# Means of many graph batches in two products, twelve buffers of masked maxima, a ring of three row pairs and a later clip of the rows

### Which function is being tuned?

```python
h = jnp.einsum('bnd,ade->bane', feat_in, W)
th = jnp.tanh(h)
attn_src = jnp.einsum('bane,aeo->bano', th, w_src)
attn_dst = jnp.einsum('bane,aeo->bano', th, w_dst)
attn = attn_src + jnp.swapaxes(attn_dst, 2, 3)
attn = jnp.where(attn >= 0, attn, LEAKY_ALPHA * attn)
attn = jnp.where(mask, jnp.float32(-999.0), attn)
attn = jax.nn.softmax(attn, axis=-1)
feat_out = jnp.einsum('banm,bame->bane', attn, h) + b
...
feat_out = jax.nn.elu(feat_out)
gate = jax.nn.sigmoid(feat_in @ H_w.T + H_b)
return gate * feat_out + (1.0 - gate) * feat_in
```

### What was edited?

The column sums of all batches are kept, and the mean products are done twice in all: for batches 0 and 1 together and for batches 2 to 15 together, with one stationary column for each batch, in place of one product a slot with the column sum repeated 128 times. The means are stored in two transfers. The masked maxima get twelve buffers in place of eight; the ring of spread rows has three head pairs in place of four. VectorE's clip of the rows goes from behind the fifth pair's maxima to the middle of the sixth pair's, and ScalarE's exponentials of the rows go from the fifth to the sixth pair. The bias rows' staging tile now lies in the maxima's buffers. Left out of the diff are the credits and declarations of the semaphores and waits that follow from them.

```diff
--- before.py
+++ after.py
@@ -33,7 +33,9 @@
 KT = D // P
 GH, GE = 12, 32
 PAIRS = GH // 2
-G_RING = 4
+G_RING = 3
+PROBS = 12
+MEANS = ((0, 2), (2, NBATCH))
 AH, AE = 6, 64
 APAIRS = AH // 2
 EPS = 1e-5
...
@@ -501,25 +503,25 @@
         wsd = sb("wsd", [P, KT, P])
         ones_r = sb("ones_r", [P, P], F32R)
         hb_rows = sb("hb_rows", [P, D], F32R)
-        hb32 = sb("hb32", [P, D])
         adjT = [sb(f"adjT{i}", [P, NT, N], BF16) for i in range(2)]
         deg = sb("deg", [P, NT])
         stats = sb("stats", [P, NT, 6])
         mv = sb("mv", [P, NT, 2])
         rstd = sb("rstd", [P, NT])
         shift = sb("shift", [P, NT])
-        colsum = sb("colsum", [P, KT])
-        cs_hi, cs_lo = sb("cs_hi", [P, KT, P], F32R), sb("cs_lo", [P, KT, P], F32R)
+        colsum = sb("colsum", [P, KT, NBATCH])
+        cs_hi, cs_lo = sb("cs_hi", [P, KT, NBATCH], F32R), sb("cs_lo", [P, KT, NBATCH], F32R)
         gate = sb("gate", [P, NT, D])
         ext = sb("ext", [P, 8])
         qb = [sb(f"qb{i}", [P, NT, 44]) for i in range(2)]
         h2 = [sb(f"h2_{i}", [P, NT, GH, GE + 1]) for i in range(2)]
         hmean = sb("hmean", [P, D])
         g_all = sb("g_all", [P, 2 * G_RING, N])
-        prob = sb("prob", [P, 8, N])
+        prob = sb("prob", [P, PROBS, N])
 
         flat_prob = prob[:, :, :].rearrange("p a n -> p (a n)")
         stage = flat_prob[:, 0:2 * KT * D].rearrange("p (i k n) -> p i k n", i=2, k=KT)
+        hb32 = flat_prob[:, 2 * KT * D:(2 * KT + 1) * D]
         oT = [sb(f"oT{i}", [P, N]) for i in range(2)]
         lone = [sb(f"lone{i}", [P, NT]) for i in range(2)]
         dn = sb("dn", [P, NT, GH])
...
@@ -590,10 +590,11 @@
             + [(("thT", k), (thT_done, k + 1)) for k in range(KT)]
             + [(("adjT", t), (adjT_done, t + 1)) for t in range(NT)]
             + [(("rows", 0), (clip_done, 1), (qbrow_done, 2))]
+
+            + [(("gap", 0), (adjT_done, 3))]
             + [(("qbT", 0), (qb_done, 1))]
 
             + [(("z", t), (gate_done, t + 1)) for t in range(NT)]
-            + [(("hm", 0), (hm_done, 1))]
         )
         assert len(front_uses) % 3 == 0
         place = {use[0]: n for n, use in enumerate(front_uses)}
...
@@ -655,9 +656,12 @@
                 sp.wait_ge(gate_done.sem, gate_done.done(batch, NT))
                 sp.sem_inc(alone_sp, 1)
                 sp.dma_start(parts["gate"][batch.index, :, :, :], gate[:, :, :]).then_inc(gate_out.sem, 16)
-                sp.wait_ge(hm_done.sem, hm_done.done(batch, 1))
+
+            def store_mean(i):
+                first, last = MEANS[i]
+                sp.wait_ge(hm_done, i + 1)
                 sp.sem_inc(alone_sp, 1)
-                sp.dma_start(parts["hmean"][batch.index, :, :], hmean[0:1, :]).then_inc(hmean_out.sem, 16)
+                sp.dma_start(parts["hmean"][first:last, 0, :], hmean[0:last - first, :]).then_inc(hmean_out, 16)
 
             def store_raw(batch):
                 sp.wait_ge(final_done.sem, final_done.done(batch, 2))
...
@@ -736,6 +741,8 @@
                     store_g(front)
                     for pr in range(G_AHEAD):
                         spread_g(front, pr)
+                if at in (1, LAST):
+                    store_mean(0 if at == 1 else 1)
                 if at in (2, 9):
                     pre = FIRST if at == 2 else SECOND
                     stored_parts(pre)
...
@@ -836,19 +843,18 @@
 
                 act.wait_ge(z_ready.sem, z_ready.done(f, 0))
                 act.wait_ge(lo_done.sem, lo_done.done(f, 0))
-                act.wait_ge(cslo_done.sem, cslo_done.done(f, 0))
-                act.wait_ge(cshi_done.sem, cshi_done.done(f, 0))
                 for k in range(KT):
                     act.wait_ge(hT_ready.sem, hT_ready.done(f, k + 1))
                     act.activation(hT_hi[:, k], bank("hT", k)[:, :], ACT.Identity,
-                                   accum_out=colsum[:, k:k + 1]).then_inc(hi_done.sem, 1)
-
-            def front_colsum(f):
-
-                act.wait_ge(hi_done.sem, hi_done.done(f, KT))
-                act.wait_ge(hm_ready.sem, hm_ready.done(f, 0))
-                act.activation(cs_hi[:, :, :], colsum[:, :].unsqueeze(2).broadcast_to([P, KT, P]),
-                               ACT.Identity, scale=1.0 / N).then_inc(cshi_done.sem, 1)
+                                   accum_out=colsum[:, k, f.index:f.index + 1]).then_inc(hi_done.sem, 1)
+
+            def split_sums(i):
+                first, last = MEANS[i]
+                act.wait_ge(hi_done.sem, hi_done.done(Batch(0, last - 1), KT))
+                if i > 0:
+                    act.wait_ge(hm_ready, i)
+                act.activation(cs_hi[:, :, 0:last - first], colsum[:, :, first:last], ACT.Identity, scale=1.0 / N
+                               ).then_inc(cshi_done, 1)
 
             def front_h(f, *tiles):
                 act.wait_ge(thT_ready.sem, thT_ready.done(f, 0))
@@ -871,10 +877,12 @@
                     act.activation(gate[:, t], bank("z", t)[:, 0:D], ACT.Tanh, scale=0.5
                                    ).then_inc(gate_done.sem, 1)
 
-            def mean(f):
-                act.wait_ge(hmean_out.sem, hmean_out.done(f, 0))
-                act.wait_ge(hm_ready.sem, hm_ready.done(f, 1))
-                act.activation(hmean[:, :], bank("hm")[:, 0:D], ACT.Copy).then_inc(hm_done.sem, 1)
+            def mean(i):
+                rows = MEANS[i][1] - MEANS[i][0]
+                if i > 0:
+                    act.wait_ge(hmean_out, 16 * i)
+                act.wait_ge(hm_ready, i + 1)
+                act.activation(hmean[0:rows, :], bank("gap")[0:rows, 0:D], ACT.Copy).then_inc(hm_done, 1)
 
             def front_adjT(f):
                 act.wait_ge(prob_done.sem, prob_done.done(f, -GH * NT))
@@ -914,11 +922,13 @@
                                ACT.Copy).then_inc(raw_done.sem, 1)
 
 
-            front_before = [[(front_norm,)], [], [(front_h, 3), (front_colsum,)], [], [(front_rows,)], []]
+            front_before = [[(front_norm,)], [], [(front_h, 3)], [], [], [(front_rows,)]]
             front_after = [[(front_transposed,)], [(front_h, 0, 1), (front_cast,), (front_h, 2)],
                            [(front_thT,), (front_adjT,)], [], [], [(front_qb,)]]
 
             def lead(at, pr):
+                if (at, pr) in ((0, 5), (LAST - 1, 5)):
+                    split_sums(0 if at == 0 else 1)
                 if at in (3, 10) and pr == 0:
                     for t in range(NT):
                         lone_share(act, le, FIRST if at == 3 else SECOND, t)
@@ -947,8 +957,10 @@
                         gates(att)
                     if tail is not None and pr == 0:
                         turned(tail, PAIRS - 1)
-                    if att is not None and pr == 0:
-                        mean(att)
+                    if (at, pr) == (1, 5):
+                        mean(0)
+                    if (at, pr) == (LAST, 0):
+                        mean(1)
                     if f is not None:
                         for step, *args in front_before[pr]:
                             step(f, *args)
...
@@ -1024,13 +1036,18 @@
             def gates(f):
                 front_linear(f, "z", range(NT), hw_hi, hw_lo, z_ready)
 
-            def mean(f):
-
-                pe.wait_ge(cshi_done.sem, cshi_done.done(f, 1))
-                pe.wait_ge(cslo_done.sem, cslo_done.done(f, 1))
-                wait_bank(pe, f, "hm")
-                split_product(bank("hm")[:, 0:D], [(cs_hi[:, k], cs_lo[:, k], w_hi[:, k], w_lo[:, k])
-                                                   for k in range(KT)]).then_inc(hm_ready.sem, 1)
+            def mean(i):
+
+                rows = MEANS[i][1] - MEANS[i][0]
+                pe.wait_ge(cshi_done, i + 1)
+                pe.wait_ge(cslo_done, i + 1)
+                if i == 0:
+                    wait_bank(pe, Batch(0, 2), "gap")
+                else:
+                    pe.wait_ge(gate_done.sem, gate_done.done(Batch(0, LAST), 2))
+                split_product(bank("gap")[0:rows, 0:D],
+                              [(cs_hi[:, k, 0:rows], cs_lo[:, k, 0:rows], w_hi[:, k], w_lo[:, k])
+                               for k in range(KT)]).then_inc(hm_ready, 1)
 
             def front_thT(f):
                 for k in range(KT):
@@ -1078,11 +1095,13 @@
 
             def slot(att, f, tail, ahead):
                 if att is not None:
+                    if att.index == 2:
+                        pe.wait_ge(hm_done, 1)
                     gates(att)
                 if tail is not None:
                     turn(tail, PAIRS - 1)
-                if att is not None:
-                    mean(att)
+                if att is not None and att.index == LAST:
+                    mean(1)
                 for pr in range(PAIRS):
                     if att is not None:
                         if pr == 0:
@@ -1094,10 +1113,12 @@
                                 n = 8 * pr + 2 * m + a
```

(55 more changed lines are left out.)

### What did one profiled run look like?

How to read it: one execution, slowest core, us unless ns; L and a number is a source line. 1 busy time by engine, 2 the same in 40 slices (tenths; PEclk the granted TensorE clock), 3 DMA queues, 4 the chain that set the end, 5 groups by cost and what they waited for, 6 DMA issues and landing times.

```text
span 1897.1 us, 30015 instructions
## 1 busy us (share of the span) xinstructions
PE 1803.0 (95%) x9360; PEld 1180.0 (62%) x9360; DVE 1539.0 (81%) x2973; ACT 1104.7 (58%) x2488; POOL 535.7 (28%) x478
## 2 busy tenths in 40 slices
PE   4999999999999999978899999999999999999996
PEld 3555555555555555536567776777777767776774
DVE  3788899999998998867688878887888788878763
ACT  4444555454454544527576766776677667766652
POOL 0000011111111011005435543554355435543100
PEclk9999999999999999989999999999999999999999
DMA  3333534334353333323342343234323432343021
GB/s 91 123 140 140 194 140 141 140 140 157 140 205 119 130 142 126 131 95 115 116 138 75 121 150 131 81 120 151 126 86 119 153 115 92 124 153 95 23 65 63
DMA packets 110832, 232.79 MB, mean 123 GB/s; under 512 B 11650, under 2 KB 73620, under 8 KB 110676
## 3 DMA queue, kind: packets, MB, share of 16 engines
q1 hardware_dynamic: 93396, 205.31, 31.3%
q10 hardware_dynamic: 17280, 25.58, 4.9%
HBM read 154.32 MB, written 63.95 MB: 115 GB/s over the span
## 4 chain that ended last, share of the span: by engine, by line
PE 85%; DVE 5%; issue 4%; ACT 4%; DMA 2%; POOL 0%; ACTq 0%; SPq 0%; DVEq 0%; POOLq 0%
PE g_ps_o L1096 18%; PE a_ps_f L1605 16%; PE a_ps_o L1672 10%; PE g_ps_f L987 9%; PE a_ps_p L1659 9%; PE a_ps_m L1605 6%; PE a_ps_s L1648 4%; PE a_ps_s L1649 4%; DVE g_prob L1225 3%; PE g_ps_t L1069 3%; PE g_ps_f L1048 2%; DMA a_rdn_all<-rdn_rows_scratch 1%; PE a_ps_f L1612 1%; PE g_ps_f L995 1%; ACT g_thT L865 1%
## 5 line engine op out<-in xcount | busy, mean ns | idle before, releaser
L1225 DVE SCALAR_TENSOR_TENSOR g_prob<-g_g_all,g_qb,g_adjT 128x512 f32<-128x512 f32 x768 | 539.8, 774 | 61.5 <-PE g_ps_o L1096 60.3
L1096 PE MATMUL g_ps_o<-g_prob,g_h 128*33 128x512 f32 x1536 | 377.9, 605 | 8.7 <-DVE g_prob L1225 8.7
L1737 DVE CUSTOM_DVE_ANT_0 a_prob<-a_ps_s,a_mask 128x512 f32<-128x512 f32 x384 | 250.0, 688 | 154.6 <-PE a_ps_s L1649 153.1
L1542 ACT ACTIVATE a_prob<-a_prob,a_neg_max 128x512 f32<-128x512 f32 x384 | 274.5, 716 | 161.8 <-DVE a_neg_max L1737 159.8
L1096 PEld LDWEIGHTS g_ps_o<-g_prob,g_h 128*33 128x33 f32 x1536 | 89.1, 111 | 238.3 <-issue 157.5
L1672 PE MATMUL a_ps_o<-a_probT,a_v 128*64 128x512 f32 x768 | 207.0, 618 | 0.7 <-DVE a_context L1762 0.7
L1659 PE MATMUL a_ps_p<-a_ident,a_prob 128*128 128x128 f32 x1536 | 202.3, 274 | 0.7 <-ACT a_probT L1548 0.5
L1659 PEld LDWEIGHTS a_ps_p<-a_ident,a_prob 128*128 128x128 f32 x1536 | 179.2, 141 | 31.8 <-ACT a_probT L1548 4.4
L770 POOL TENSOR_TENSOR g_rstd<-g_mv,a_minus_half 128x4 f32<-128x4 f32 x16 | 19.3, 1205 | 631.4 <-DVE g_mv L1145 616.1
L398 ACT ACTIVATE a_half<-a_ps_f,a_b_cols 64x512 fp32r<-64x512 f32 x192 | 131.1, 683 | 91.4 <-PE a_ps_f L1605 86.6
L1648 PE MATMUL a_ps_s<-a_half,a_half 128*128 128x512 f32 x384 | 154.9, 404 | 10.0 <-DMA a_half<-a_half 6.3
(11 more groups left out here) (153 smaller groups left out, 3656.6 us busy)
## 6 DMA issues: line engine op xcount, KB each, us to landing
g_g_all<-g_rows_scratch SPq DMA_DIRECT2D x96, 512.0 KB, 5.9
raw_scratch<-g_raw SPq DMA_DIRECT2D x16, 794.0 KB, 3.5
a_raw<-raw_scratch SPq DMA_DIRECT2D x16, 794.0 KB, 6.2
g_xin<-x SPq DMA_DIRECT2D x16, 768.0 KB, 6.4
h_scratch<-g_h SPq DMA_DIRECT2D x16, 768.0 KB, 3.4
gate_scratch<-g_gate SPq DMA_DIRECT2D x16, 768.0 KB, 5.7
a_gate<-gate_scratch SPq DMA_DIRECT2D x16, 768.0 KB, 8.5
a_h<-h_scratch SPq DMA_DIRECT2D x16, 768.0 KB, 9.9
```

The costliest lines, as they stand in the source:

```text
L1096: pe.matmul(ps_o[pr % 2][64 * a:64 * a + GE + 1, :], h2[att.parity][:, m, h], prob[:, n % 8], start=m == 0, stop=m == NT - 1).then_inc(pro ...
L1225: dve.scalar_tensor_tensor(out=prob[:, n % 8], in0=g_all[:, g_slot(b, pr) + a], scalar=qb[p][:, m, h:h + 1], in1=adjT[p][:, m], op0=ALU.ma ...
L1542: act.activation(tile, tile, ACT.Exp, bias=neg_max[:, h, t:t + 1], scale=-1.0, accum_out=den[:, h, t:t + 1]).then_inc(exp_done.sem, 1)
L1737: dve.tensor_tensor_reduce(out=prob[:, prob_slot(b, g, t, a)], in0=ps_s[a][:, :], in1=mask[b.parity][:, t], scale=-1.0 / AE ** 0.5, scalar ...
```

### How long did it take before?

| what | value |
|---|---|
| time, median of 3 runs (lowest to highest) | 1899.35 us (1898.21 to 1902.37) |
| the profiled execution: its own time, its span | 1899.63 us, 1897.1 us |
| PE busy over the span | 1803.0 us (95%) |
| DVE busy | 1539.0 us (81%) |
| ACT busy | 1104.7 us (58%) |
| POOL busy | 535.7 us (28%) |
| stage 110 to 160 us (graph phase): PE, DVE, ACT busy of 50.00 us | 49.51, 43.25, 25.07 us |
| stage 660 to 710 us (graph phase): PE, DVE, ACT busy of 50.00 us | 48.86, 46.54, 24.97 us |

### What was expected?

It took TensorE as the graph phase's apparent bound, with the chain passing to VectorE each slot. 15 slots x (1.4 sixth pair + 0.1 mean - 0.5 late rows) = 15 us saved, giving 1884 us, range 1870 to 1900.

### Faster or slower?

New time over old: 1.0083, so slower.

The changed kernel takes 1914.45 us (median; 1914.23 to 1917.55) against 1898.78 us for the kernel before, measured beside it: a ratio of 1.0083, 95% interval 1.0066 to 1.0100. It is slower by about 16 us, where 15 us less were forecast. The profiled execution spans 1912.4 us.

The account below looks back on a forecast made before the run.

Parts of the forecast that it names:

- 0.5 us a slot for two effects together: Graph phase: allowance for rows landing late after the clip's later end and the fourth pair's rows waiting behind other transfers.
- The strongest other way: Next slot's first maxima: later rows hold them up 2 us a slot, time about 1908 us; chance of slower 0.13.
- The mean off the path: TensorE's nine mean matmuls, about 1.6 us a slot: removing them mostly lengthens its wait for h, gaining 0.1 us a slot.
- a wait for h of 22.9 us: TensorE waiting for h beside the chain through VectorE and ScalarE: 22.9 us in all, read as 1.4 us a slot.
- The sixth pair: VectorE paces TensorE's products there; twelve buffers and half the maxima before the clip save at most 1.4 us a slot, 21 us.

### Why was the prediction wrong?

**The cause.** The time went up because VectorE waits in thirteen slots of the graph phase for the spread rows of the fourth head pair, 4.9 to 6.8 us in each: its waits for rows are 81.5 us in all, where the kernel before had 1.1 us. VectorE then makes the sixth pair's masked maxima late, and TensorE's products that read them take 95.7 us over all slots in place of 79.9 us. With a ring of three pairs the fourth pair's rows can't be loaded at the head of the slot any more, and the program issues their spread behind the store of raw, the store of the gates and the loads of adj and x. The store of raw waits for a step that VectorE does just before the third pair's maxima, so in one slot (about 417 us) VectorE has 5.29 us of work left when the group of transfers starts, and the rows are there only 11.4 us after that. Moving that one spread ahead of those transfers, with nothing else altered, brought the changed kernel from 1914.45 to 1871.19 us, the wait for rows from 81.5 to 8.9 us and the sixth pair's products to 59.0 us. The ring of three put alone into the kernel before cost 22 us (ratio 1.0122, interval 1.0097 to 1.0147); there the wait for rows in part took the place of waits for buffers, which fell from 60.3 to 14.5 us.

**The step that failed.** The prediction took 0.5 us a slot for two effects together, the rows of the fourth pair behind other transfers and the later clip. It named the first, gave no working for the 0.5 us, and mis-sized it: by the run with the spread moved it costs 43 us, over 15 slots 2.9 us each. With 2.9 in the place of 0.5, the prediction's own sum gives 21 us more, where 16 were measured. The size could have been read from the trace before. Another load in the same place, the spread of the fifth and sixth pairs, was issued at 415.36 us, 4.4 us after VectorE began the third pair's maxima (VectorE and SyncE, kernel before):

```profile
...
411.00 5.29 DVE L1225 SCALAR_TENSOR_TENSOR g_prob<-g_g_all,g_qb,g_adjT 128x512 f32<-128x512 f32 x8
...
415.36 1.18 SPq L679 DMA_DIRECT2D g_g_all<-g_rows_scratch  x2
...
```

Those maxima take 5.3 us. A spread took 5.9 us in the median to land, and the one issued at 415.36 took 7.8 us. That would leave VectorE 5 to 7 us short (4.4 + 5.9 - 5.3, or with 7.8), and the wait came out at 4.9 to 6.8 us. VectorE had hardly any room for it: before the change it was busy 43 to 47 us of every 50 in the graph phase, so 3 to 7 us were spare. It then paced the sixth pair's products (in that slot 8.2 us from first to last, where one slot before took 4.94).

The Trainium skill's page "DMA: Bandwidth & Descriptors" says under "Queues, rings and completion order" that on each DMA engine descriptors are consumed in ring order. The trace agrees as far as one slot of each kernel can show: issued behind the four other transfers the spread landed after 8.01 us, and issued ahead of them, in the run with the spread moved, after 6.6 us. The moved spread gains more by the time of its issue: 3.4 us after VectorE began the third pair's maxima in the first case, 4.6 us ahead of them in the second.

**The strongest other way** was given as the later clip holding up the next slot's first maxima, at about 1908 us. The size was near by luck and the mechanism wrong: with the clip put back in the fifth pair the kernel took 1916.99 us (1.0097, interval 1.0073 to 1.0121), no better than with it moved, and in the changed kernel the thirteen long waits for rows stand ahead of the fourth pair's maxima and not ahead of the first.

**The mean off the path.** That removing the mean's matmuls gives little, since TensorE is held up behind them anyway, held in the main: alone, the mean in two products gave 5.6 us (0.9970, interval 0.9957 to 0.9983) out of the 22 us that the matmuls are worth. The forecast's 0.1 us a slot was too little; it was about 0.4. But the reading behind it was wrong: a wait for h of 22.9 us was taken as 1.4 us a slot, and 20.2 us of it is one wait ahead of the first slot, which leaves 0.2 us a slot. In the run with the mean alone the wait in the slots rose by only 3.8 us; most of the rest went into slower products, of the first head pair and of the transposes of h.

**The sixth pair.** That VectorE paces it, and that more buffers with the clip between its halves end that, was right. With the rows on time (that spread moved ahead) and twelve buffers the pair takes 3.63 us like the fifth; over all slots its products take 59.0 us where they took 79.9, which is 20.9 us less where 21 were forecast. The whole change is then worth 28 us (0.9856, interval 0.9830 to 0.9881), against 22.5 us of gains in the prediction's sum. It needs all twelve buffers: with ten, and everything else the same, the pair takes 4.67 us and the kernel 1892.56 us, of whose 8 us of gain the mean alone makes 5.6.

What stays open is how the gain in the sixth pair divides between the buffers and the clip's place; no run took the two apart with the rows on time.

### To carry to other kernels

When a change makes a ring shorter, look for the first load that loses its early slot, and follow it through the program order of the queue that issues it: which transfers stand ahead of it there, and on which engine's step they wait. If that step belongs to the engine that needs the load, the two are in a loop, and the wait is the time from that step to the landing, less the work that the engine has in between (here 11.4 - 5.3 us). Compare that wait with the engine's spare time over a whole slot. A transfer put a few lines earlier can be worth more than added buffers: here 43 us against some 20 us for the last two of twelve buffers. And before a sum of waits is divided by the number of slots, look at its longest wait.

### What was not expected of the hardware?

In most slots the first eight maxima take longer than the others, the same instruction at the same shape. In the kernel before they take 5.4 us in four of the sixteen slots, like the others, and 6.6 to 8.4 us in twelve. They lie in the chain between h2 and h, so this costs 1.2 to 3.0 us there in each of the twelve. The timelines of VectorE and of GpSimd in one of them, before:

```profile
...
395.66 7.64 DVE L1225 SCALAR_TENSOR_TENSOR g_prob<-g_g_all,g_qb,g_adjT 128x512 f32<-128x512 f32 x8
...
395.78 1.50 POOL L278 TENSOR_TENSOR a_raw<-a_raw,a_h 128x384 f32<-128x384 f32 x1
397.24 1.46 POOL L276 TENSOR_TENSOR a_raw<-a_raw,a_gate 128x384 f32<-128x384 f32 x1
398.78 1.33 POOL L278 TENSOR_TENSOR a_raw<-a_raw,a_h 128x384 f32<-128x384 f32 x1
```

GpSimd works beside them, on stored results of earlier batches. Of the 768 maxima of the kernel before, 35 take over 0.8 us, and each of these overlaps an instruction of GpSimd; of the 713 that overlap none, not one takes over 0.76 us. The 55 that overlap one take some 24 us more in all than as many at the mean of the others (an estimate from these durations). GpSimd's times in the trace are rough and no run moved its work, so that it is what slows them is likely but not shown.
